# x through GpSimd's queue, high steps in a row and a normalisation in PSUM: a recommender tower on eight cores

## The chip, the cores and the metric

The kernel runs on one Trainium2 chip, on all 8 cores of it, each with its own 256 of the 2048 rows and with all the weights; no core talks to another. The metric is the device time of one execution in microseconds, that of the slowest core. Each core has TensorE (PE in the profile, its weight loads PEld), VectorE (DVE), ScalarE (ACT), GpSimd (POOL) and SyncE (SP), which run side by side and wait for each other by semaphores only.

## The reference, cut to what matters

```python
linear_out = x @ linear_w + linear_b
deep_out = silu(x @ deep1_w + deep1_b)
deep_out = silu(deep_out @ deep2_w + deep2_b)
cross_term = x * (x @ cross_w.T) + cross_b
cross_out = cross_term @ proj_w + proj_b
combined = concatenate([linear_out, deep_out, cross_out], axis=-1)
combined = (combined - bn_mean) * rsqrt(bn_var + 1e-3) * bn_gamma + bn_beta
out = silu(combined @ out_w + out_b)
mu, var = mean(out, -1), mean(square(out - mu), -1)      # biased variance
out = (out - mu) * rsqrt(var + 1e-6) * ln_gamma + ln_beta
```

x is 2048 x 1024, the five inner weights are 1024 x 1024, out_w is 3072 x 1024, all float32.

## The kernel before, in words

**Precision.** Each operand is split in two: a high half, the value rounded to fp32r (ScalarE copies it), and a low half, the rest (VectorE subtracts). A product is high x high, high x low and low x high. Weights and activations both go through this: a chunk of weights is loaded to `w_raw`, ScalarE writes its high half (L417, L425; it counts on `w_hi`), VectorE its low half (L520, L528; it counts on `w_ready`). x is split likewise, block by block, on `x_hi` (L413) and `x_ready` (L515).

**Feature layers.** There are 40 tiles of 128 features x 256 rows, in the order deep1, cross, deep2, proj, linear, 8 each. A tile adds up 8 blocks of 128 inputs. Each block takes a high step (L292: the high weights against both halves of the activations, 512 columns) and a low step (L297: the low weights against the high activations, 256 columns); both have a weight load of their own. Tile t uses PSUM bank t % 8 and chunk t of the weights. From tile 8 on a tile first waits for both halves of its chunk and then alternates low and high steps (`feature_step`).

**The first layer** starts before all its data is there. Its weights come in 17 pieces (`LEAD`), c = 0 to 7: an even c holds the weights of two blocks of x for tiles 0 to 3, an odd c the same blocks for tiles 4 to 7. The pieces of c below 6 take their high steps in a row, then their low steps. x comes in 8 blocks x0 to x7 of 128 KB; each is loaded by SP (L257) just ahead of the piece that needs it first, x0 ahead of c = 0, x1 before its second half, x2 and x3 before the halves of c = 2, x4 and x5 before those of c = 4, x6 and x7 before those of c = 6. All weights go through SP as well (L276, L280). GpSimd loads the small parameters `prm` (L664) at once and makes `scale` and `shift` from them; later it loads the three rows `out_bias`, `ln_gamma`, `ln_beta`.

**Splits ahead.** `w_split` has 6 slots. The chunk that is split with tile t is given by `split_with`: chunks 9, 10 and 11 with tiles 0 to 2, none with tiles 3 to 6, and from tile 7 on chunk t + 5, so chunk 12 with tile 7. ScalarE and VectorE work strictly in order: for tile t ScalarE does the low part of the sum, the high half of the previous tile's value, the split, then the tile's value; VectorE does the total, the previous tile's low half, the split, then the rest.

**Output stage.** 24 blocks of the combined features against out_w, for two blocks of 128 rows (r = 0, 1), in 5 pieces of up to 512 columns (`Z_PIECES`; the pieces of r = 1 are 512, 256 and 256 columns in banks 2, 4 and 5), three matmuls each (L372, L374, L377). Behind the last matmul of a piece come Silu on ScalarE (L507, from PSUM to y in SBUF), the statistics on VectorE (L617, L622), then centring with the mean and ln_gamma (L624, one instruction of 1024 columns), beside it on GpSimd var + eps and its power -0.5 (L693, L694), and the finish with ln_beta (L633) in the pieces that are stored (`STORES`; for r = 1 columns 0 to 256, 256 to 640 and 640 to 1024).

Of the kernel before, what the change touches and what calls it, by code (L numbers as in the profile page):

```python
# [17 lines left out]
ROWS, D = 2048, 1024  # L18
R = ROWS // CORES
RT = R // P  # L20
K = D // P
N = 512
BANKS = 8
Q = 256
WIDE = 4
OUTER = 6
# [6 lines left out]
SPLIT = 6  # L33
AHEAD = SPLIT - 1
# [5 lines left out]
ALU = mybir.AluOpType  # L40
ACT = mybir.ActivationFunctionType
# [8 lines left out]
Z_PIECES = ((0, 0, 512, 0), (0, 512, 1024, 1), (1, 0, 512, 2), (1, 512, 768, 4), (1, 768, 1024, 5))  # L50
# [3 lines left out]
Z_MAIN = Z_PIECES[:3] + (WHOLE,)  # L54


STORES = ((0, 0, 512), (0, 512, 1024), (1, 0, 256), (1, 256, 640), (1, 640, 1024))


X_PIECES = tuple((k, k + 1) for k in range(K))  # L60
# [18 lines left out]
def split_count(c):  # L79

    return sum(piece[0] <= c for piece in LEAD) + max(c + 1 - K, 0)


def rec_tower(nc, x_t, stream, params, rows, out):
    ctx = ExitStack()
    with ctx:  # L86
# [3 lines left out]
        def sem(name):  # L90
# [11 lines left out]
        source = {"deep1": x_split, "cross": x_split, "deep2": h1_split,  # L102
                  "proj": cross_split, "linear": x_split}
        x_raw = sb("x_raw", [P, K, R])
# [8 lines left out]
        y = sb("y", [P, RT, D])  # L113
        out_bias = sb("out_bias", [P, D])
        ln_gamma = sb("ln_gamma", [P, D])
# [9 lines left out]
        stats = sb("stats", [P, RT, D // Q, 6])  # L125
        mv = sb("mv", [P, RT, 2])
        rstd = sb("rstd", [P, RT])
        bank = ctx.enter_context(nc.psum_tensor("bank", [P, 8, N], F32))

        prm_loaded = sem("prm_loaded")  # L130
        x_loaded = [sem(f"x_loaded{i}") for i in range(len(X_PIECES))]
# [7 lines left out]
        x_ready = sem("x_ready")  # L139
        w_hi = sem("w_hi")  # L140
        w_ready = sem("w_ready")
# [15 lines left out]
        silu_z = sem("silu_z")  # L157
        stats_ready = sem("stats_ready")
        mv_ready = sem("mv_ready")
        rstd_ready = sem("rstd_ready")  # L160
        y_centred = sem("y_centred")
# [6 lines left out]
        def z_out(piece):  # L168
            r, lo, hi, b = piece
            return bank[:, b, 0:hi - lo]  # L170
# [19 lines left out]
        def split_with(t):  # L190


            if t < SPLIT + OUTER - K - 1:
                return K + 1 + t
            return t + AHEAD if t + AHEAD >= SPLIT + OUTER else None

        def x_piece_of(k):
            return next(i for i, (lo, hi) in enumerate(X_PIECES) if lo <= k < hi)
# [54 lines left out]
        @block.sync  # L253
        def _(sp):
            def load_x(i):
                lo, hi = X_PIECES[i]
                sp.dma_start(x_raw[:, lo:hi, :], x_t[lo:hi].rearrange("k p r -> p k r")).then_inc(x_loaded[i], 16)  # L257

            def lead_source(i):

                c, lo, hi = LEAD[i]
                if c % 2:
                    pair = stream[WIDE + lo // (2 * P):WIDE + hi // (2 * P), :, c // 2 * 2 * P:(c // 2 + 1) * 2 * P]
                    return pair.rearrange("m p n -> p m n")
                return stream[c // 2, :, lo:hi]

            def lead_target(i):

                return lead(w_raw, i).rearrange("p (m n) -> p m n", n=2 * P) if LEAD[i][0] % 2 else lead(w_raw, i)

            for i, (c, _, _) in enumerate(LEAD):
                for piece in x_with(i):
                    load_x(piece)
                if c >= RAW:
                    sp.wait_ge(w_ready, split_count(c - RAW))
                sp.dma_start(lead_target(i), lead_source(i)).then_inc(lead_loaded[i], 16)  # L276
            for c in range(K, CHUNKS):

                sp.wait_ge(w_ready, split_count(c - RAW))
                sp.dma_start(w_raw[:, c % RAW, :], stream[c]).then_inc(w_loaded[c % RAW], 16)  # L280
            for i, (r, lo, hi) in enumerate(STORES):

                sp.wait_ge(y_final, i + 1)
                sp.dma_start(out[r * P:(r + 1) * P, lo:hi], y[:, r, lo:hi]).then_inc(y_stored, 16)
            sp.wait_ge(y_stored, 16 * len(STORES))


        @block.tensor
        def _(pe):
# [9 lines left out]
            def feature_step(b, hi, lo, act, k):  # L299

                if k == 0:
                    hi_step(b, hi, act, k)
                    return lo_step(b, lo, act, k)
                lo_step(b, lo, act, k)
                return hi_step(b, hi, act, k)
# [43 lines left out]
            for t in range(K, TILES):  # L349
                layer, m = layer_of(t)  # L350

                pe.wait_ge(w_ready, split_count(t))

                wait_bank_read(pe, t - BANKS)
                if m == 0 and layer in ("deep2", "proj"):

                    pe.wait_ge(act_ready, K * (LAYERS.index("deep1" if layer == "deep2" else "cross") + 1))
                hi, lo = (w_split[:, t % SPLIT, h, :].rearrange("p (k f) -> p k f", k=K) for h in range(2))
                for k in range(K):
                    last = feature_step(t % BANKS, hi[:, k, :], lo[:, k, :], source[layer], k)  # L360
                last.then_inc(chunk_done, 1)


# [45 lines left out]
        def _(act):  # L409
# [90 lines left out]
            for i, piece in enumerate(Z_PIECES):  # L500
                r, lo, hi, _ = piece

                if piece in Z_MAIN:
                    act.wait_ge(z_biased, i + 1)
                else:
                    act.wait_ge(z_done, i + 1)
                nc.scalar.activation(y[:, r, lo:hi], z_out(piece), ACT.Silu).then_inc(silu_z, 1)  # L507


        @block.vector  # L510
        def _(dve):
# [101 lines left out]
            def piece_stats(i):  # L613
                r, lo, hi, _ = Z_PIECES[i]
                dve.wait_ge(silu_z, i + 1)
                for at in range(lo, hi, Q):
                    nc.vector.bn_stats(stats[:, r, at // Q, :], y[:, r, at:at + Q]).then_inc(stats_ready, 1)  # L617

            def centre(r):

                dve.wait_ge(stats_ready, D // Q * (r + 1))
                nc.vector.bn_aggr(mv[:, r, :], stats[:, r, :, :].rearrange("p h s -> p (h s)")).then_inc(mv_ready, 1)  # L622
                dve.wait_ge(mv_ready, r + 1)
                nc.vector.scalar_tensor_tensor(out=y[:, r, :], in0=y[:, r, :], scalar=mv[:, r, 0:1],  # L624
                                               in1=ln_gamma[:, :], op0=ALU.subtract,
                                               op1=ALU.mult).then_inc(y_centred, 1)

            def finish(i):

                r, lo, hi = STORES[i]  # L630
                dve.wait_ge(y_centred, r + 1)
                dve.wait_ge(rstd_ready, r + 1)
                nc.vector.scalar_tensor_tensor(out=y[:, r, lo:hi], in0=y[:, r, lo:hi], scalar=rstd[:, r:r + 1],  # L633
                                               in1=ln_beta[:, lo:hi], op0=ALU.mult, op1=ALU.add).then_inc(y_final, 1)


# [18 lines left out]
        def _(pool):  # L655
            links = [0]

            def link(ins):
# [2 lines left out]
                links[0] += 1  # L661
                pool.wait_ge(pool_chain, links[0])

            pool.dma_start(prm[:, :], params).then_inc(prm_loaded, 16)  # L664
            link(nc.gpsimd.memset(exps[:, :], -0.5))
            link(nc.gpsimd.memset(bn_eps[:, :], BN_EPS))
# [71 lines left out]
```

## Time and profile before

| | us |
|---|---|
| three timed runs | 196.41, 196.46, 214.77 |
| median | 196.46 |
| the profiled execution | 195.9 |
| its span on the slowest core (core 7), first to last instruction | 193.9 |
| spans of the eight cores | 192.5 to 193.9 |
| TensorE busy in that span | 184.3 (95%) |

The third run lies far above the two others, which agree within 0.05 us; these two stand for the kernel. The span is that of the core shown; the profiled execution's time is 2.0 us longer than it. TensorE's busy time counts overlapping matmuls as they are modelled, so its pitch is read from start to start.

### The profile page before, as it was taken

How to read it: one execution, taken by the hardware profiler on the slowest of the kernel's cores; microseconds unless marked ns; L12 is line 12 of the kernel's file. 1: busy time of each engine (PE TensorE's matmuls, PEld its weight loads, DVE VectorE, ACT ScalarE, POOL GpSimd, SP SyncE). 2: the span in 40 equal slices, each digit the busy share in tenths (PEclk: the TensorE clock that was granted, in tenths of full speed). 3: DMA queues.
4: the chain of work that ended last, by engine and by line, in shares of the span. 5: the costliest groups of instructions: out<-in, count | busy, mean ns of one | idle time of the engine just before them, and what ended most of it. 6: DMA issues, size and time to landing. Idle time of an engine off the chain costs nothing.

```text
span 193.9 us, 2702 instructions; the slowest of 8 cores (192.5 to 193.9 us)
## 1 busy us (share of the span) xinstructions
PE 184.3 (95%) x974; PEld 158.2 (82%) x974; DVE 129.6 (67%) x201; ACT 111.4 (57%) x192; POOL 14.1 (7%) x24
## 2 busy tenths in 40 slices
PE   7799999999999999999999999999999999999950
PEld 7688888878888888888888888888888888888850
DVE  1277659779999787789876777854543455463684
ACT  3376659798997767689567656843344433421120
POOL 2293000300000000000000000000000000000311
PEclk9999999999999999999999999999999999999996
DMA  3999998999887746457785565578675560000023
GB/s 51 272 289 286 342 317 284 280 251 289 266 235 229 249 173 216 144 186 224 220 283 173 186 212 195 150 236 292 210 206 175 185 198 5 0 0 0 3 108 108
DMA packets 13885, 37.47 MB, mean 193 GB/s; under 512 B 1440, under 2 KB 5152, under 8 KB 13872
## 3 DMA queue, kind: packets, MB, share of 16 engines
q1 hardware_dynamic: 13408, 35.66, 58.6%
q0 software_dynamic: 464, 1.64, 3.6%
q8 instruction: 8, 0.13, 0.3%
q14 instruction: 5, 0.04, 0.1%
HBM read 36.25 MB, written 1.05 MB: 192 GB/s over the span
## 4 chain that ended last, share of the span: by engine, by line
PE 74%; DMA 9%; ACT 4%; DVE 4%; SPq 4%; issue 2%; POOLq 1%; DVEq 0%; POOL 0%; ACTq 0%
PE bank L292 27%; PE bank L297 13%; PE bank L377 11%; PE bank L374 11%; PE bank L372 11%; DMA w_raw<-stream 9%; SPq L276 2%; ACT w_split L425 2%; DVE w_split L528 2%; SPq L257 2%; DVE totals L546 1%; POOLq L86 1%; ACT lows L446 1%; ACT h_split L485 1%; ACT vals L473 1%
## 5 line engine op out<-in xcount | busy, mean ns | idle before, releaser
L528 DVE TENSOR_TENSOR w_split<-w_raw,w_split 128x1024 fp32r<-128x1024 f32 x56 | 68.5, 1224 | 36.8 <-ACT w_split L425 36.7
L425 ACT ACTIVATE w_split<-w_raw 128x1024 fp32r<-128x1024 f32 x56 | 58.8, 1052 | 29.8 <-PE bank L377 28.0
L292 PE MATMUL bank<-x_split,w_split 128*128 128x512 f32 x192 | 63.3, 398 | 1.6 <-ACT w_split L417 1.3
L297 PE MATMUL bank<-x_split,w_split 128*128 128x256 f32 x192 | 45.2, 279 | 0.0
L292 PEld LDWEIGHTS bank<-x_split,w_split 128*128 128x128 f32 x192 | 34.1, 188 | 8.6 <-ACT w_split L417 1.9
L297 PEld LDWEIGHTS bank<-x_split,w_split 128*128 128x128 f32 x192 | 34.4, 188 | 2.6 <-DVE w_split L520 0.3
L292 PE MATMUL bank<-cross_split,w_split 128*128 128x512 f32 x64 | 22.0, 396 | 0.0
L292 PE MATMUL bank<-h_split,w_split 128*128 128x512 f32 x64 | 22.0, 396 | 0.0
L520 DVE TENSOR_TENSOR w_split<-w_raw,w_split 128x512 fp32r<-128x512 f32 (+1 forms) x17 | 11.1, 662 | 9.0 <-ACT w_split L417 8.7
L297 PE MATMUL bank<-cross_split,w_split 128*128 128x256 f32 x64 | 16.5, 279 | 0.0
L297 PE MATMUL bank<-h_split,w_split 128*128 128x256 f32 x64 | 16.5, 279 | 0.0
L417 ACT ACTIVATE w_split<-w_raw 128x512 fp32r<-128x512 f32 (+1 forms) x17 | 10.3, 607 | 9.2 <-DMA w_raw<-stream 8.8
L451 ACT ACTIVATE lows<-bank,shift,scale 128x256 f32<-128x256 f32 x16 | 9.0, 560 | 10.9 <-PE bank L292 10.9
L374 PE MATMUL bank<-w_split,h_split 128*128 128x512 f32 (+1 forms) x38 | 13.5, 356 | 0.0
L372 PE MATMUL bank<-w_split,h_split 128*128 128x512 f32 (+1 forms) x38 | 13.5, 356 | 0.0
L292 PEld LDWEIGHTS bank<-cross_split,w_split 128*128 128x128 f32 x64 | 11.5, 188 | 2.2
L292 PEld LDWEIGHTS bank<-h_split,w_split 128*128 128x128 f32 x64 | 11.5, 188 | 2.2
L377 PE MATMUL bank<-w_split,h_split 128*128 128x512 f32 (+1 forms) x38 | 12.9, 356 | 0.0
L297 PEld LDWEIGHTS bank<-h_split,w_split 128*128 128x128 f32 x64 | 12.1, 189 | 0.7
L297 PEld LDWEIGHTS bank<-cross_split,w_split 128*128 128x128 f32 x64 | 12.1, 188 | 0.7
L374 PE MATMUL bank<-w_split,proj_norm 128*128 128x512 f32 x32 | 12.5, 389 | 0.0
L372 PE MATMUL bank<-w_split,deep_norm 128*128 128x512 f32 x32 | 12.5, 389 | 0.0
(66 smaller groups left out, 229.7 us busy)
## 6 DMA issues: line engine op xcount, KB each, us to landing
w_raw<-stream SPq DMA_DIRECT2D x56, 512.0 KB, 4.6
w_raw<-stream SPq DMA_DIRECT2D x15, 256.0 KB, 7.8
x_raw<-x_t SPq DMA_DIRECT2D x8, 128.0 KB, 6.9
out_bias<-rows POOLq DMA_DIRECT2D x1, 512.0 KB, 6.5
ln_gamma<-rows POOLq DMA_DIRECT2D x1, 512.0 KB, 7.5
ln_beta<-rows POOLq DMA_DIRECT2D x1, 512.0 KB, 10.0
out<-y SPq DMA_DIRECT2D x2, 256.0 KB, 2.1
out<-y SPq DMA_DIRECT2D x2, 192.0 KB, 2.0
```

The source lines that it names most:

```text
L257: sp.dma_start(x_raw[:, lo:hi, :], x_t[lo:hi].rearrange("k p r -> p k r")).then_inc(x_loaded[i], 16)
L276: sp.dma_start(lead_target(i), lead_source(i)).then_inc(lead_loaded[i], 16)
L292: return nc.tensor.matmul(bank[:, b, :], w, act[:, k, :, :].rearrange("p h r -> p (h r)"), start=k == 0, stop=k == K - 1)
L297: return nc.tensor.matmul(bank[:, b, 0:R], w, act[:, k, 0, :], start=False, stop=False)
L372: nc.tensor.matmul(z_out(p), hi, w_hi_part[:, p[1]:p[2]], start=q == first, stop=False, skip_group_check=joins)
L374: nc.tensor.matmul(z_out(p), hi, w_lo_part[:, p[1]:p[2]], start=False, stop=False, skip_group_check=joins)
L377: last = nc.tensor.matmul(z_out(p), lo, w_hi_part[:, p[1]:p[2]], start=False, stop=q in stops or p is WHOLE and q == tail - 1, skip_group_ ...
L417: nc.scalar.activation(lead(w_split[:, :, 0, :], i), lead(w_raw, i), ACT.Copy).then_inc(w_hi, 1)
L425: nc.scalar.activation(w_split[:, c % SPLIT, 0, :], w_raw[:, c % RAW, :], ACT.Copy).then_inc(w_hi, 1)
L451: done = nc.scalar.activation(low, part, ACT.Identity, bias=shift[:, at:at + 1], scale=scale[:, at:at + 1])
L520: nc.vector.tensor_tensor(lead(w_split[:, :, 1, :], i), lead(w_raw, i), lead(w_split[:, :, 0, :], i).bitcast(F32), ALU.subtract).then_inc( ...
L528: nc.vector.tensor_tensor(w_split[:, c % SPLIT, 1, :], w_raw[:, c % RAW, :], w_split[:, c % SPLIT, 0, :].bitcast(F32), ALU.subtract).then_ ...
```

## The change

It has five parts. SP no longer issues x2 to x7. GpSimd issues them as its first work, two by two: x2 once x0 is split, x4 once c = 0 is split, x6 once c = 1 is split (low halves counted on `w_ready`), each odd block right behind the even one, and only then prm. From tile 8 on a tile waits for the high half of its chunk, does its 8 high steps in a row, then waits for the low half and does its 8 low steps. Chunk 12 is split with tile 4 and none with tile 7; chunks from 13 on are split as before. For r = 1 Silu writes its result back into PSUM, the statistics and the centring work there in the three pieces, and the finish reads PSUM and writes y. The stores of r = 1 are the three pieces, 512, 256 and 256 columns, in place of 256, 384 and 384.

```diff
-STORES = ((0, 0, 512), (0, 512, 1024), (1, 0, 256), (1, 256, 640), (1, 640, 1024))
+STORES = ((0, 0, 512), (0, 512, 1024)) + tuple(p[:3] for p in Z_PIECES if p[0] == 1)
...
         def split_with(t):
             if t < SPLIT + OUTER - K - 1:
                 return K + 1 + t
-            return t + AHEAD if t + AHEAD >= SPLIT + OUTER else None
+            if t == WIDE:
+                return SPLIT + OUTER
+            return t + AHEAD if t >= K else None
...
             def load_x(i):
                 lo, hi = X_PIECES[i]
+                if lo > 1:
+                    return
                 sp.dma_start(x_raw[:, lo:hi, :], x_t[lo:hi].rearrange("k p r -> p k r")).then_inc(x_loaded[i], 16)
...
-                pe.wait_ge(w_ready, split_count(t))
+                pe.wait_ge(w_hi, split_count(t))
                 wait_bank_read(pe, t - BANKS)
...
                 for k in range(K):
-                    last = feature_step(t % BANKS, hi[:, k, :], lo[:, k, :], source[layer], k)
+                    nc.tensor.matmul(bank[:, t % BANKS, :], hi[:, k, :],
+                                     source[layer][:, k, :, :].rearrange("p h r -> p (h r)"), start=k == 0, stop=False)
+                pe.wait_ge(w_ready, split_count(t))
+                for k in range(K):
+                    last = nc.tensor.matmul(bank[:, t % BANKS, 0:R], lo[:, k, :], source[layer][:, k, 0, :],
+                                            start=False, stop=k == K - 1)
                 last.then_inc(chunk_done, 1)
...
-                nc.scalar.activation(y[:, r, lo:hi], z_out(piece), ACT.Silu).then_inc(silu_z, 1)
+                to = z_out(piece) if r else y[:, r, lo:hi]
+                nc.scalar.activation(to, z_out(piece), ACT.Silu).then_inc(silu_z, 1)
...
-                    nc.vector.bn_stats(stats[:, r, at // Q, :], y[:, r, at:at + Q]).then_inc(stats_ready, 1)
+                    part = z_out(Z_PIECES[i])[:, at - lo:at - lo + Q] if r else y[:, r, at:at + Q]
+                    nc.vector.bn_stats(stats[:, r, at // Q, :], part).then_inc(stats_ready, 1)
...
-                nc.vector.scalar_tensor_tensor(out=y[:, r, :], in0=y[:, r, :], scalar=mv[:, r, 0:1],
-                                               in1=ln_gamma[:, :], op0=ALU.subtract,
-                                               op1=ALU.mult).then_inc(y_centred, 1)
+                parts = [(z_out(p), p[1], p[2]) for p in Z_PIECES if p[0] == 1] if r else [(y[:, 0, :], 0, D)]
+                for part, lo, hi in parts:
+                    nc.vector.scalar_tensor_tensor(out=part, in0=part, scalar=mv[:, r, 0:1], in1=ln_gamma[:, lo:hi],
+                                                   op0=ALU.subtract, op1=ALU.mult).then_inc(y_centred, 1)
...
                 r, lo, hi = STORES[i]
-                dve.wait_ge(y_centred, r + 1)
+                part = z_out(Z_PIECES[i]) if r else y[:, r, lo:hi]
+                dve.wait_ge(y_centred, i if r else 1)
                 dve.wait_ge(rstd_ready, r + 1)
-                nc.vector.scalar_tensor_tensor(out=y[:, r, lo:hi], in0=y[:, r, lo:hi], scalar=rstd[:, r:r + 1],
+                nc.vector.scalar_tensor_tensor(out=y[:, r, lo:hi], in0=part, scalar=rstd[:, r:r + 1],
                                                in1=ln_beta[:, lo:hi], op0=ALU.mult, op1=ALU.add).then_inc(y_final, 1)
...
+            for i, (lo, hi) in enumerate(X_PIECES):
+                if lo < 2:
+                    continue
+                if lo == 2:
+                    pool.wait_ge(x_ready, 1)
+                elif lo % 2 == 0:
+                    pool.wait_ge(w_ready, split_count(lo // 2 - 2))
+                pool.dma_start(x_raw[:, lo:hi, :], x_t[lo:hi].rearrange("k p r -> p k r")).then_inc(x_loaded[i], 16)
             pool.dma_start(prm[:, :], params).then_inc(prm_loaded, 16)
```

## Rows read from the trace of the kernel before

**Rows 1.** Spans of all cores, with TensorE's mean granted clock.

```profile
core 6: 192.5 us, clock 0.994
core 7: 193.9 us, clock 0.991
```

**Rows 2.** Timeline of core 7, first 25 us: start, duration, instruction, count, idle before.

```profile
1.25 0.70 POOL L664 DMA_DIRECT2D prm<-params  x1 [0.80 <-POOLq L731]
...
4.04 1.63 SPq L257 DMA_DIRECT2D x_raw<-x_t  x1
...
10.06 2.02 DVE L520 TENSOR_TENSOR w_split<-w_raw,w_split 128x512 fp32r<-128x512 f32 x3 [0.47 <-ACT w_split L417]
...
11.57 1.08 PE L292 MATMUL bank<-x_split,w_split 128*128 128x512 f32 x4
...
19.98 1.09 PE L292 MATMUL bank<-x_split,w_split 128*128 128x512 f32 x4
```

**Rows 3.** Timeline of core 6, the first high steps of c = 1.

```profile
9.97 1.20 PE L292 MATMUL bank<-x_split,w_split 128*128 128x512 f32 x4
```

**Rows 4.** Stretches of core 7; the last two columns are DMA share and GB/s.

```profile
3.00:4.00 1.00, 1.00 (x7) 1.00 (x7) 0.43 (x1) 0.36 (x1) 0.00 (x0) 1.00 0.93 56
...
7.00:8.00 1.00, 0.64 (x3) 0.48 (x4) 0.43 (x1) 0.31 (x1) 0.00 (x0) 1.00 1.03 361
```

**Rows 5.** DMA issues: count, size of each, median us from issue to landing.

```profile
x_raw<-x_t SPq DMA_DIRECT2D x8, 128.0 KB, 6.9
...
ln_beta<-rows POOLq DMA_DIRECT2D x1, 512.0 KB, 10.0
...
prm<-params POOLq DMA_DIRECT2D x1, 68.0 KB, 6.8
```

**Rows 6.** Timeline of core 7, ScalarE: Silu of tile 0.

```profile
30.16 0.51 ACT L473 ACTIVATE vals<-totals,prm 128x256 f32<-128x256 f32 x1 [0.41 <-DVE totals L546]
```

**Rows 7.** Timeline of core 7 around tile 12.

```profile
39.42 0.63 PE L292 MATMUL bank<-x_split,w_split 128*128 128x512 f32 x2
...
41.63 1.23 DVE L528 TENSOR_TENSOR w_split<-w_raw,w_split 128x1024 fp32r<-128x1024 f32 x1 [0.50 <-ACT w_split L425]
...
42.91 0.50 PE L292 MATMUL bank<-x_split,w_split 128*128 128x512 f32 x1 [0.32 <-DVE w_split L528]
...
45.59 0.63 PE L292 MATMUL bank<-x_split,w_split 128*128 128x512 f32 x2
...
48.37 0.63 PE L292 MATMUL bank<-x_split,w_split 128*128 128x512 f32 x2
```

**Rows 8.** Waits of core 4: waiter, releaser, us in total, times, longest.

```profile
PEld bank L292 <- DVE w_split L528: 1.4, 1, 1.4
```

**Rows 9.** Chain of core 7 in the output stage: start, us, what.

```profile
122.39 0.45 PE bank L377 x2
...
186.77 0.12 PE bank L374
186.89 0.13 PE bank L377
```

**Rows 10.** Timeline of core 7, the end, with both powers on GpSimd.

```profile
183.24 0.57 POOL L694 TENSOR_TENSOR rstd<-rstd,exps 128x1 f32<-128x1 f32 x1
...
188.22 1.31 DVE L624 SCALAR_TENSOR_TENSOR y<-y,mv,ln_gamma 128x1024 f32<-128x1024 f32 x1
...
188.53 1.40 POOL L694 TENSOR_TENSOR rstd<-rstd,exps 128x1 f32<-128x1 f32 x1
...
190.04 1.54 DVE L633 SCALAR_TENSOR_TENSOR y<-y,rstd,ln_beta 128x256 f32<-128x256 f32 x3 [0.51 <-POOL rstd L694]
```

**Rows 11.** Groups by line and shape: busy us, mean ns of one, idle before.

```profile
L417 ACT ACTIVATE w_split<-w_raw 128x512 fp32r<-128x512 f32 x15 | 9.5, 633 | 4.6 <-DMA w_raw<-stream 4.2
...
L551 DVE SCALAR_TENSOR_TENSOR vals<-bank,scale,lows 128x256 f32<-128x256 f32 x16 | 7.7, 482 | 3.2 <-ACT lows L451 3.2
...
L633 DVE SCALAR_TENSOR_TENSOR y<-y,rstd,ln_beta 128x256 f32<-128x256 f32 x1 | 0.5, 485 | 0.5 <-POOL rstd L694 0.5
```

## Prediction

> **What bounds the kernel now.** I read the spans of the cores first. The slowest core sets the time, and core 7 is 1.4 us behind core 6 at about the same clock [rows 1], so what differs between cores counts in full. I then read core 7 in order of time and asked at each stage which engine waits. From 11.57 us TensorE runs without a break on the first layer: six groups of four high and four low steps in 8.41 us, 1.402 us a group, up to 19.98 us [rows 2]. After that it stops once only, at tile 12 (below), until its last matmul ends at 187.02 us [rows 9]. So the time has three parts: when the continuous run begins, the pitch of the matmuls, and what follows the last one.
>
> The beginning waits for transfers. c = 1, where the continuous run begins, starts at 11.57 us on core 7 [rows 2] and at 9.97 us on core 6 [rows 3]. That 1.60 us is all of the difference between the two cores and 0.2 us more. Between 3 and 4 us the DMA engines are 93% busy and move 56 GB/s [rows 4]: a few packets hold them. prm, 68 KB, takes 6.8 us to land, as long as the median x block of 128 KB [rows 5]. Whether prm's packets cause the hold or share it, this trace does not say.
>
> **The change part by part.**
>
> *x and prm.* SP loses six issues of x, the first of them the one at 4.04 us that took 1.63 us [rows 2]. SP's time I cost at nothing: behind it stand the issues of w, and these wait for the DMA engines, which are busy [rows 4]; if those had room, w would come earlier by up to the time of the issues. On GpSimd's queue six issues at about 0.70 us each (that of prm) [rows 2] now stand ahead of prm, with three waits. Behind these waits stand prm, three memsets and the chain that makes scale and shift. x2 and x3 go out when x0 is split on VectorE. x4 and x5 wait for the third split of w, the first of the three in the row at 10.06 us, so 10.75 us; x6 and x7 for the fifth, 12.08 us [rows 2]. prm then goes out near 14 us and lands, by its own 6.8 us [rows 5], near 21 us, 13 us later than now. ScalarE first needs it for tile 0's Silu at 30.16 us [rows 6]. The scale chain behind it moves by the same 13 us; it is asked for at tile 16, four tiles behind tile 12 at 42.91 us [rows 7]. So the late prm costs nothing; its cover is the first layer, and without that it would cost up to the 13 us.
>
> What is gained or lost is the order of bytes at the start. Gone are prm's 68 KB. New there are x2 and x3, 256 KB, which used to queue behind c = 1 and now come through a second queue beside it. Bound from below: core 7 becomes as good as core 6, -1.6 us. Bound from above: prm was innocent and the 188 KB net push c = 1 back; at the 361 GB/s of the eighth microsecond [rows 4] that is +0.5 us. The middle is -0.55 us; I take -0.8 us, nearer the gain, since a microsecond at 56 instead of 361 GB/s costs 305 KB, more than the 188 KB that are added.
>
> One rule speaks against this part: the Trainium skill (DMA: Bandwidth & Descriptors, section "Issuing engines are not separate DMA queues") has transfers issued by any engine end on the same 16 DMA engines and interleave there, so that another issuing engine saves issue time only. By that rule the start would gain nothing from the second queue as such, which is case (c) below. The trace does not decide it: prm on GpSimd's queue and x on SP's land equally late.
>
> *Chunk 12 at tile 4.* TensorE's tiles are 2.78 us apart (45.59 to 48.37 us, the second matmul of each of these rows begins a tile). Tile 11 begins 0.23 us behind 39.42 us, so tile 12 should begin at 42.43 us; it begins at 42.91 us, when VectorE has split chunk 12, from 41.63 us on [rows 7]. That is 0.48 us on core 7; on core 4, which is earlier, the weight load waited 1.4 us [rows 8]. Split behind tile 4, chunk 12 is ready some 3 us earlier and the stop is gone. What moves in its place: tiles 5 to 7 and then chunk 13's split stand behind it on ScalarE and VectorE. One split costs them about 1.2 us at tile 4, and they have it back at tile 7, where none is left, but for some 0.4 us, as VectorE's half holds the totals of tiles 5 and 6. Chunk 13's low half then comes up to 0.4 us late for tile 13; the new order of waits hides this, as a tile needs its low half only behind eight high steps (1.9 us). Taken: -0.5 us on core 7, with 0 and -1.4 us as ends.
>
> *High steps in a row.* Each of 32 tiles now has 8 high steps, a wait, 8 low steps. The count is the same and the wait is long fulfilled, so the pitch is what matters. Now it is 2.78 us a tile [rows 7]. The nearest row is the first layer's groups of four and four, with the same kind of operands and a wait between: twice 1.402 us, 2.80 us. The output stage has rows of one kind, 0.45 us for two of 512 columns and 0.12 us for one of 256 [rows 9]: eight of each give 8 x 0.225 + 8 x 0.12 = 2.76 us. Above, no row bounds it; I take the same distance on the other side of the nearest row, 2.84 us. Over 32 tiles these are +0.6, -0.6 and +1.9 us. I take the nearest row, +0.6 us, the one part that I expect to cost.
>
> *Normalisation in PSUM.* For the second row block Silu writes PSUM in place, the statistics read it, the centring is three instructions (512, 256, 256 columns) and the finish reads PSUM and writes y. One input in PSUM changes little: 256 columns take 482 ns so and 485 ns from SBUF alone [rows 11]. Silu's write into PSUM has no row; I bound it by a tenth of a microsecond either way and take none. Three instructions for 1024 columns take 1.54 us (the finish) and one takes 1.31 us (the centring) [rows 10]: +0.23 us on VectorE. The finish has three pieces of 1024 columns before and after, 1.54 us.
>
> But GpSimd ends last there. Its pow takes 0.57 us at 183.24 us, while VectorE does nothing, and 1.40 us at 188.53 us, beside the centring that ends at 189.53 us [rows 10]. It ends 0.40 us behind the centring, so it seems to stand while VectorE reads two SBUF operands. With the first operand in PSUM that reason is gone: pow would end near 189.1 us, ahead of the centring at 188.22 + 1.54 = 189.76 us. The finish starts there and ends at 191.30 us, now 190.04 + 1.54 = 191.58 us: -0.28 us, and -0.1 us for the last store, 128 KB instead of 192 KB. If GpSimd still stands, pow ends at 189.76 + 0.40 = 190.16 us, and the tail is 0.2 us longer. I take -0.4 us.
>
> The Trainium skill has this as a rule (SBUF — State Buffer, section "Who interferes with whom"): a VectorE instruction with two SBUF inputs contends with a GpSimd instruction that reads SBUF, one with a single SBUF input does not. By that rule the tail is the -0.4 us; the trace shows the first half of it, 1.40 against 0.57 us, and has no row for the second.
>
> **The sum.** On core 7: -0.8 (start) - 0.5 (tile 12) + 0.6 (rows) - 0.4 (tail) = -1.1 us. The profiled execution took 195.9 us, of which 193.9 us are span; that makes 194.8 us. The two runs shown that agree, 196.41 and 196.46 us, lie 0.5 us above the profiled one, so the forecast is 195.3 us. A measurement of this kernel tells about 2%, 3.9 us, from no change.
>
> **The rivals.** (a) *The pitch falls to that of the output stage and the start is won in full:* -0.6 for +0.6 and -1.6 for -0.8, 193.3 us. For it: the output stage holds its pitch over 65 us. Against it: no row with these operands shows it. (b) *Slower: x4 comes too late through GpSimd.* TensorE wants c = 4 at 19.98 us [rows 2]. In front of it ScalarE splits the block and the weights, each in at most 0.63 us [rows 11], so x4 has to land by 18.7 us; issued at 10.75 us it has 7.9 us. prm took 6.8 us, but ln_beta, third in a row on GpSimd's queue, 10.0 us [rows 5]. From 7.9 us on TensorE stands; at 10 us it stands 2.0 us, and the splits behind x4 with it, as ScalarE works in order. With no gain at the start that is 195.3 + 0.8 + 2.0 = 198.1 us. Against it: ln_beta is four times as large. (c) *The start is not won:* x2 and x3 take from c = 1 what prm gives back, 196.1 us; the words "paced by the splits" are then without effect. (d) *GpSimd still stands in the tail:* 195.3 + 0.6 = 195.9 us.
>
> **How the numbers follow.** Forecast 0.45, (a) 0.13, (b) 0.14, (c) 0.18, (d) 0.10. The range leaves out the far half of (a) and of (b): 193.4 to 197.4 us. Faster by over 2% (below 192.5 us) needs (a) and 0.8 us more, 0.03; slower by over 2% (above 200.4 us) needs (b) at twice its price, 0.02; within 2%, 0.95.
>
> **What would show it.** Start: c = 1 near 10.8 us on the slowest core, and x4 landed before 18.7 us. Tile 12: no wait for its split, and chunk 13's low half there before the ninth step. Rows: tiles 2.80 us apart. Tail: GpSimd's pow of the second block near 0.6 us, the finish without idle time before it, and some 6.5 us from the last matmul to the end where there are 6.9 us now. I am wrong if the tiles come closer than 2.78 us, if ScalarE waits for x behind c = 3, or if c = 1 starts later than 11.6 us on the slowest core.

## The result and the profile after

The changed kernel takes 195.34 us (median of four runs, 195.16 to 195.46) against 196.44 us for the kernel before on the same chip: a ratio of 0.9926, 95% interval 0.9897 to 0.9955. The interval lies below 1, so a small gain is there; by the 2% bound it is no change. The forecast was 195.3 us. The sum behind it holds less well than the time: two of its four terms missed, in opposite directions. A few runs lie far above the others of their kernel (here the 214.77 us of the kernel before, in the experiments seven of 199 us and more): ratios and means over runs leave them out, medians don't.

The profiled run took 195.3 us. The spans of its fastest and slowest core, with TensorE's mean granted clock, to be read beside [rows 1]:

```profile
core 5: 191.6 us, clock 0.993
...
core 7: 193.3 us, clock 0.993
```

**The start.** The timeline of core 7, in the columns of [rows 2]:

```profile
5.62 0.54 POOL L691 DMA_DIRECT2D x_raw<-x_t  x1
...
10.43 1.06 POOL L691 DMA_DIRECT2D x_raw<-x_t  x2 [4.27 <-DVE w_split L534]
...
10.99 1.08 PE L299 MATMUL bank<-x_split,w_split 128*128 128x512 f32 x4
...
12.04 1.06 POOL L691 DMA_DIRECT2D x_raw<-x_t  x2 [0.55 <-DVE w_split L534]
...
13.10 0.53 POOL L692 DMA_DIRECT2D prm<-params  x1
...
22.27 1.32 ACT L430 ACTIVATE w_split<-w_raw 128x512 fp32r<-128x512 f32 x2 [1.97 <-DMA w_raw<-stream]
...
22.95 1.19 PE L299 MATMUL bank<-x_split,w_split 128*128 128x512 f32 x4 [0.59 <-ACT w_split L430]
```

c = 1 starts at 10.99 us, where it started at 11.57 us: 0.58 us won. GpSimd issues x and then prm in the order that the change asks for. Then c = 5 stands: it starts at 22.95 us, 0.59 us idle. Before, it started without a stop:

```profile
22.78 1.09 PE L292 MATMUL bank<-x_split,w_split 128*128 128x512 f32 x4
```

The gain of c = 1 is gone and 0.17 us more. The chain of work that ended last (start, us, what) says why:

```profile
8.21 14.03 DMA w_raw<-stream
22.27 0.64 ACT w_split L430
22.95 1.19 PE bank L299 x4
```

SP issued this first piece of chunk 5 at 8.21 us, and it landed at 22.25 us; before, it was issued at 11.07 us and landed at 19.89 us. So SP, without the issues of x2 to x5, came to it 2.86 us earlier, and it landed 2.36 us later (mean of the cores: 21.25 us, before 19.64 us). x6, x7 and prm, 324 KB, now land ahead of it by 19.48, 20.90 and 21.18 us on this core; in the kernel before x6 and x7 landed behind it, at 20.86 and 22.75 us, and prm far ahead, at 8.03 us. From 16 to 20 us the DMA engines are full at 308 GB/s, so 324 KB are 1.1 us, an estimate that covers less than half of the 2.36 us. More bytes of pieces that land later are moved meanwhile too: by 22.25 us the engines moved some 5.2 MB, and what had landed is 4.0 MB; before, by 19.89 us, 4.5 and 3.7 MB. How the engines share their time between the two queues these traces do not show. The same landing of chunk 5 is on the chain of four of the eight cores.

x4 comes later too, at 17.89 us where it landed at 15.43 us, and ScalarE waits for it behind c = 3, which the prediction names as a sign of being wrong:

```profile
17.91 0.42 ACT L426 ACTIVATE x_split<-x_raw 128x256 fp32r<-128x256 f32 x1 [1.07 <-DMA x_raw<-x_t]
```

On core 2 this wait is 2.8 us. On core 7 TensorE does not stand for it; c = 4 follows c = 3 without a stop. The page's DMA issues (count, KB each, median us to landing) beside [rows 5]:

```profile
w_raw<-stream SPq DMA_DIRECT2D x15, 256.0 KB, 11.1
x_raw<-x_t POOLq DMA_DIRECT2D x6, 128.0 KB, 7.6
```

An x block through GpSimd's queue lands no sooner after its issue, 7.6 us, than one through SP's did, 6.9 us [rows 5].

The stretches of core 7 in the columns of [rows 4], two of them:

```profile
3.00:4.00 1.00, 1.00 (x7) 1.00 (x6) 0.00 (x0) 0.26 (x1) 0.00 (x0) 1.00 0.27 9
4.00:5.00 1.00, 1.00 (x6) 1.00 (x6) 0.42 (x1) 0.16 (x1) 0.08 (x1) 1.00 0.06 22
```

On this core the hold at the start is still there, with prm not yet issued: 9 and 22 GB/s, and the engines that were 93% busy before [rows 4] are busy 27% and 6% of the time. So a hold needs no prm. But core 7 is the extreme: in the fourth microsecond the eight cores now move 9 to 138 GB/s, 78 on the mean, where they moved 5 to 56, 33 on the mean. Whether prm deepens the hold the experiments have to say.

**Tile 12 and the rows.** TensorE's timeline on core 7:

```profile
39.87 2.00 PE L368 MATMUL bank<-x_split,w_split 128*128 128x512 f32 x8
41.70 1.12 PE L372 MATMUL bank<-x_split,w_split 128*128 128x256 f32 x8
42.66 2.00 PE L368 MATMUL bank<-x_split,w_split 128*128 128x512 f32 x8
...
45.45 2.00 PE L368 MATMUL bank<-x_split,w_split 128*128 128x512 f32 x8
...
120.87 0.40 PE L385 MATMUL bank<-w_split,deep_norm 128*128 128x512 f32 x1
```

Tile 11's eight high steps and eight low steps, the high steps of tiles 12 and 13, and the first matmul of the output stage. Tile 12 begins 2.79 us behind tile 11, without a stop, 0.25 us earlier than before [rows 7] although tile 11 began 0.22 us later (39.87 against 39.65 us). Tiles 12 to 39 take (120.87 - 42.66) / 28 = 2.793 us each. Before, a tile of the same kind and the start of the output stage stood here:

```profile
51.18 0.63 PE L292 MATMUL bank<-x_split,w_split 128*128 128x512 f32 x2
...
121.31 0.39 PE L372 MATMUL bank<-w_split,deep_norm 128*128 128x512 f32 x1
```

The second matmul of the rows at 45.59, 48.37 [rows 7] and 51.18 us begins a tile: one tile took 2.78 us and the next 2.81 us, and so on in turn (2.777 and 2.817 us). From tile 14, at 48.60 us, on the mean was (121.31 - 48.60) / 26 = 2.797 us; counted from tile 12 it is 2.800 us, since that tile took 2.92 us behind its stop. So the new order is 0.004 us a tile shorter, 0.1 us over 32 tiles.

On core 2, VectorE's split of chunk 13 (L542) and TensorE's tile 13 (L368):

```profile
43.80 1.23 DVE L542 TENSOR_TENSOR w_split<-w_raw,w_split 128x1024 fp32r<-128x1024 f32 x1
...
44.33 0.86 PE L368 MATMUL bank<-x_split,w_split 128*128 128x512 f32 x3
```

The low half is ready at 45.03 us, 0.7 us behind the tile's start, and nobody waits: it is wanted only behind the high steps. Between 32 and 45 us no core has a stop; before, five of them stood there, at tile 12.

**The end.** Core 7 beside [rows 10]:

```profile
186.31 0.28 PE L390 MATMUL bank<-w_split,h_split 128*128 128x256 f32 x1
...
187.79 1.54 DVE L642 SCALAR_TENSOR_TENSOR bank<-bank,mv,ln_gamma 128x512 f32<-128x512 f32 x3
...
188.10 0.55 POOL L722 TENSOR_TENSOR rstd<-rstd,exps 128x1 f32<-128x1 f32 x1
189.24 1.53 DVE L651 SCALAR_TENSOR_TENSOR y<-bank,rstd,ln_beta 128x512 f32<-128x512 f32 x3
```

The pow takes 0.55 us in place of 1.40 us and is done before the centring; the finish follows the centring without idle time. From the last matmul's start to the last finish's end it is 4.46 us on every core, 4.85 us before. At the span's end 0.31 us of these 0.39 us are left (mean of the cores); behind the finish the kernel is 0.08 us slower.

### The profile page after: what moved, and what is told of

Its sections match the earlier page's. It is cut to its first block, busy times and chain, and to the rows that moved or that the text cites. A ratio compares the mean times of both kernels' runs of the same rounds, so it can differ in the third digit from the quotient of the medians.

```text
span 193.3 us, 2704 instructions; the slowest of 8 cores (191.6 to 193.3 us)
## 1 busy us (share of the span) xinstructions
PE 184.0 (95%) x974; PEld 159.0 (82%) x974; DVE 129.6 (67%) x203; ACT 110.8 (57%) x192; POOL 16.4 (8%) x30
## 4 chain that ended last, share of the span: by engine, by line
PE 85%; DMA 7%; SPq 4%; DVE 2%; issue 1%; ACT 1%; DVEq 0%
PE bank L368 30%; PE bank L372 16%; PE bank L385 11%; PE bank L390 11%; PE bank L387 11%; DMA w_raw<-stream 7%; SPq L283 3%; PE bank L299 3%; PE bank L304 1%; DVE y L651 1%; DVE bank L642 1%; SPq L264 0%; ACT w_split L430 0%; DVE stats L632 0%; DVEq L88 0%
## 5 line engine op out<-in xcount | busy, mean ns | idle before, releaser
L542 DVE TENSOR_TENSOR w_split<-w_raw,w_split 128x1024 fp32r<-128x1024 f32 x56 | 68.5, 1224 | 35.3 <-ACT w_split L438 35.2
L368 PE MATMUL bank<-x_split,w_split 128*128 128x512 f32 x128 | 32.0, 392 | 0.0
L368 PEld LDWEIGHTS bank<-x_split,w_split 128*128 128x128 f32 x128 | 23.1, 189 | 4.1
L299 PE MATMUL bank<-x_split,w_split 128*128 128x512 f32 x64 | 19.3, 400 | 1.6 <-ACT w_split L430 1.6
L372 PEld LDWEIGHTS bank<-x_split,w_split 128*128 128x128 f32 x128 | 17.5, 190 | 1.2
L372 PE MATMUL bank<-x_split,w_split 128*128 128x256 f32 x128 | 17.8, 282 | 0.0
L534 DVE TENSOR_TENSOR w_split<-w_raw,w_split 128x512 fp32r<-128x512 f32 (+1 forms) x17 | 11.1, 662 | 7.5 <-ACT w_split L430 7.4
L368 PE MATMUL bank<-h_split,w_split 128*128 128x512 f32 x64 | 16.0, 392 | 0.0
L368 PE MATMUL bank<-cross_split,w_split 128*128 128x512 f32 x64 | 16.0, 392 | 0.0
L299 PEld LDWEIGHTS bank<-x_split,w_split 128*128 128x128 f32 x64 | 11.1, 188 | 3.8 <-ACT w_split L430 2.1
L721 POOL TENSOR_TENSOR rstd<-mv,ln_eps 128x1 f32<-128x1 f32 x2 | 1.4, 702 | 146.7 <-DVE mv L637 146.7
L368 PEld LDWEIGHTS bank<-h_split,w_split 128*128 128x128 f32 x64 | 11.5, 189 | 2.1
L368 PEld LDWEIGHTS bank<-cross_split,w_split 128*128 128x128 f32 x64 | 11.5, 189 | 2.1
L387 PE MATMUL bank<-w_split,deep_norm 128*128 128x512 f32 x32 | 12.5, 389 | 0.0
L385 PE MATMUL bank<-w_split,deep_norm 128*128 128x512 f32 x32 | 12.5, 389 | 0.0
## 6 DMA issues: line engine op xcount, KB each, us to landing
w_raw<-stream SPq DMA_DIRECT2D x15, 256.0 KB, 11.1
```

The costliest lines, as they stand in the source:

```text
L299: return nc.tensor.matmul(bank[:, b, :], w, act[:, k, :, :].rearrange("p h r -> p (h r)"), start=k == 0, stop=k == K - 1)
L368: nc.tensor.matmul(bank[:, t % BANKS, :], hi[:, k, :], source[layer][:, k, :, :].rearrange("p h r -> p (h r)"), start=k == 0, stop=False)
L372: last = nc.tensor.matmul(bank[:, t % BANKS, 0:R], lo[:, k, :], source[layer][:, k, 0, :], start=False, stop=k == K - 1)
L385: nc.tensor.matmul(z_out(p), hi, w_hi_part[:, p[1]:p[2]], start=q == first, stop=False, skip_group_check=joins)
L387: nc.tensor.matmul(z_out(p), hi, w_lo_part[:, p[1]:p[2]], start=False, stop=False, skip_group_check=joins)
L534: nc.vector.tensor_tensor(lead(w_split[:, :, 1, :], i), lead(w_raw, i), lead(w_split[:, :, 0, :], i).bitcast(F32), ALU.subtract).then_inc( ...
```

## The experiments

*Theory 1* is the prediction's: the start is won by sending prm late and x through a second queue. *Theory 2*: the hold isn't prm's, and the x blocks and prm that now come ahead take from c = 5 what c = 1 gains. The kernels ran in three groups, each beside the kernel before. "Core" is the mean span of all cores over the runs. The last three columns come from the profiled run, as means of eight cores. "c = 1" is the time at which TensorE begins c = 1. "Start" is the time at which it would have begun the first layer, had it run from there to tile 11 without a stop: the start of tile 11 less 16 groups of 1.402 us and three tiles (2.793 us each with steps in rows, else 2.800 us). "Stop" is what tiles 11 to 13 take beyond that.

| kernel | median us | ratio to before, 95% | core us | c = 1 us | start us | stop us |
|---|---|---|---|---|---|---|
| first pair: before | 196.44 | | | 10.57 | 7.88 | 0.48 |
| after | 195.34 | 0.9926 (0.9897, 0.9955) | 192.70 | 10.31 | 8.21 | 0 |
| group 1: before | 195.87 | | 193.10 | | | |
| e1, after, x by SP | 195.02 | 0.9963 (0.9938, 0.9988) | 192.43 | 10.70 | 8.01 | 0 |
| e2, before + x part | 195.77 | 1.0007 (0.9969, 1.0046) | 192.92 | 10.67 | 8.25 | 0.23 |
| e3, before + prm late | 195.86 | 1.0009 (0.9981, 1.0037) | 193.11 | 10.09 | 7.38 | 0.80 |
| e4, after, x one by one | 194.62 | 0.9930 (0.9911, 0.9950) | 192.12 | 9.97 | 7.73 | 0 |
| group 2: before | 196.00 | | 193.18 | | | |
| e5, before + rows | 195.65 | 0.9976 (0.9952, 1.0001) | 193.05 | 10.68 | 7.95 | 0.31 |
| e6, before + split at 4 | 195.56 | 0.9990 (0.9956, 1.0025) | 193.05 | 10.62 | 8.14 | 0.34 |
| e7, before + PSUM | 195.89 | 0.9989 (0.9964, 1.0015) | 192.92 | 10.17 | 7.59 | 0.45 |
| e8, after, three pieces in SBUF | 195.02 | 0.9945 (0.9922, 0.9969) | 192.28 | 10.15 | 7.88 | 0 |
| group 3: before | 196.75 | | 193.87 | | | |
| e9, after | 195.39 | 0.9934 (0.9908, 0.9959) | 192.73 | 10.16 | 8.41 | 0 |
| e10, after, x one by one | 195.18 | 0.9926 (0.9903, 0.9949) | 192.61 | 10.24 | 8.20 | 0 |
| e11, after, x by SP, prm late | 194.70 | 0.9916 (0.9883, 0.9949) | 192.23 | 10.22 | 7.79 | 0.01 |
| e12, as e1 | 195.66 | 0.9938 (0.9918, 0.9958) | 192.74 | 10.62 | 8.21 | 0.09 |

The kernel before itself has medians from 195.87 to 196.75 us, so kernels are compared inside a group. Start differs by 0.2 to 0.5 us between two traces of one kernel (after and e9; e1 and e12; e4 and e10): a single one decides nothing below that.

**e1 and e12, the changed kernel with x and prm as before.** e12 is the same kernel again.

```diff
-                if lo > 1:
-                    return
...
-            for i, (lo, hi) in enumerate(X_PIECES):
...
             pool.dma_start(prm[:, :], params).then_inc(prm_loaded, 16)
```

> The changed kernel with its first part undone: SP issues all of x in the old places, prm goes out at once. Theory 1 (the prediction: the start is won, 0.8 us, because prm is out of the way and x has a queue of its own): 0.8 us slower than the changed kernel's 195.34 us, so 196.1 us. Theory 2 (read from the two traces: the hold of the DMA engines at 3 to 5 us has nothing to do with prm, and x4 to x7 running ahead take from c = 5 what c = 1 gains): no slower than the changed kernel, 195.1 to 195.5 us, with no wait of TensorE at c = 4 or c = 5.

> The changed kernel with all of x by SyncE and the parameters by GpSimd at once, both as in the kernel before. Against the kernel with the parameters late it prices the parameters alone, now that chunk 12 no longer stops TensorE: Theory 1 0.8 us slower than the changed kernel, Theory 2 0 to 0.4 us less than the changed kernel and 0.2 to 0.5 us more than the kernel with late parameters. A rival (the parameters' place is worth nothing): level with it within 0.1 us.

Undoing the part costs nothing at the start: 8.01 and 8.21 us, against 8.21, 8.41 and (e8) 7.88 us with it. Core means agree in group 3 (192.74 and 192.73 us). Theory 1's 0.8 us isn't there. Theory 2 holds for e1 and not for e12, whose median is 0.3 us above e9's and 1.0 us above e11's; the rival that prm's place is worth nothing missed too.

**e2, x part alone in the kernel before.**

```diff
+                if lo > 1:
+                    return
...
+            for i, (lo, hi) in enumerate(X_PIECES):
...
             pool.dma_start(prm[:, :], params).then_inc(prm_loaded, 16)
```

> The kernel before with the first part alone: x2 to x7 through GpSimd's queue, then prm. Theory 1: 0.8 us faster than before's 196.43 us, 195.6 us. Theory 2: within 0.3 us of before, with c = 1 earlier and TensorE waiting for the weights of c = 4 or c = 5 by 0.3 to 0.8 us on most cores.

The ratio shows no gain, and the core mean is 0.18 us lower: alone, the part wins next to nothing. In its trace, of a run of 197.99 us, core 0 ends 2.3 us or more behind the others; those seven have a mean start of 7.81 us, so the 8.25 us say little.

**e3, the kernel before with prm late alone.**

```diff
+            pool.wait_ge(w_ready, split_count(1))
             pool.dma_start(prm[:, :], params).then_inc(prm_loaded, 16)
```

> The kernel before with prm alone moved: GpSimd issues it once the fifth piece of weights is split; x stays on SP. Theory 1 (prm's packets hold the DMA engines at the start): the first piece of c = 0 lands 1 to 2 us earlier, 195.6 us. Theory 2 (the hold is not prm's): the engines are held at 3 to 5 us as before, the slowest core begins c = 1 after 11 us, within 0.3 us of 196.43 us.

Start falls to 7.38 us, the lowest of all, and the time doesn't move, as the stop grows to 0.80 us. Neither theory foresaw this: the first piece of c = 0 lands no earlier than before (5.67 us on the mean of the cores, 5.48 us before), against theory 1, and no core begins c = 1 after 10.66 us, against theory 2. The chain that ended last on its slowest core, core 1:

```profile
15.81 11.50 DMA w_raw<-stream
27.34 1.07 ACT w_split L425
28.43 1.23 DVE w_split L528
29.65 0.35 DVE totals L546
...
41.50 1.24 DVE w_split L528
42.78 0.50 PE bank L292
```

c = 1 starts at 10.27 us on this core, 1.30 us ahead of core 7 before [rows 2], and tile 12 at 42.78 us, only 0.13 us ahead of it [rows 7]. The stop at tile 12 is the end of a chain of ScalarE and VectorE that begins with the landing of the first whole chunk, chunk 8, at 27.3 us. On core 7 before, that chunk landed at 27.5 us, so the landing hardly follows TensorE's start, and a won start is waited away there.

**e4 and e10, the changed kernel with x4 to x7 one by one.** e10 is the same kernel again, beside e9.

```diff
-                elif lo % 2 == 0:
-                    pool.wait_ge(w_ready, split_count(lo // 2 - 2))
+                elif lo >= 4:
+                    pool.wait_ge(w_ready, 2 * lo - 5)
```

> The changed kernel with x4, x5, x6 and x7 let go one by one, at the third, fifth, seventh and ninth split of weights, instead of two at the third and two at the fifth. Theory 1 (x is best early): no gain, 195.3 us or up to 0.5 us slower as x5 and x7 come later. Theory 2 (x early is what delays c = 5): the first piece of c = 5 lands 0.5 to 1.5 us earlier, TensorE's wait there (0.2 to 0.7 us) is gone, 194.8 us.

> The changed kernel with x blocks 4 to 7 issued one by one, each when the second-last weight piece before it has been split, instead of two at a time early. Theory 1 (the start was won in full by taking x off SyncE's queue and the parameters late): no difference from the changed kernel, within 0.2 us. Theory 2 (blocks 4 to 7 and the parameters land ahead of the sixth weight chunk, and chunk 5 pays for it): 0.4 to 0.7 us less than the changed kernel, the wait of 0.64 us that core 7 shows at chunk 5.

e4 came to 194.62 us, near Theory 2's 194.8 us. In group 3 the gain over e9 is 0.2 us, less than Theory 2 asked; the core mean falls by 0.12 us. The first piece of chunk 5 lands at 19.58 us on the mean of the cores, where it is 21.10 us in e9, with SP's issues as early (8.23 and 8.28 us): the early x blocks are what makes it late, as Theory 2 says. But the wait only changed its name. Waits of core 7 of e10, 12 to 32 us (waiter, releaser, us in total, times, longest):

```profile
ACT x_split L426 <- DMA x_raw<-x_t: 8.0, 6, 1.7
PEld bank L299 <- ACT w_split L430: 1.2, 2, 0.8
```

Now ScalarE waits for x, and the splits of weights behind it. Pacing moves the late transfer about.

**e9, the changed kernel again.**

> The changed kernel itself, beside three kernels that differ from it at the start alone, all on one chip. Expected of both theories: 0.7 to 1.1 us below the kernel before on the same chip, as measured first (195.34 against 196.44 us). It is the base line of this group; Theory 2 makes it the slowest of the four.

Core 7 shows the wait at c = 5 in full. In the chain:

```profile
8.38 13.93 DMA w_raw<-stream
```

In TensorE's timeline:

```profile
23.02 1.20 PE L299 MATMUL bank<-x_split,w_split 128*128 128x512 f32 x4 [1.64 <-ACT w_split L430]
```

This core was early at c = 1 and stood 1.64 us at c = 5, which it began at the same time as the late core 7 of the first trace. Against before the kernel gains 1.4 us here, more than the 0.7 to 1.1 us expected, and it is not the slowest of its group, which is e12.

**e11, x by SP as before, prm late, all else changed.**

```diff
-                if lo > 1:
-                    return
...
-            for i, (lo, hi) in enumerate(X_PIECES):
...
+            pool.wait_ge(w_ready, split_count(1))
             pool.dma_start(prm[:, :], params).then_inc(prm_loaded, 16)
```

> The changed kernel with all of x issued by SyncE, as before, and the parameters by GpSimd once both halves of chunk 0 are split. Theory 1: the queue of x matters, so this is 0.3 to 0.8 us slower than the changed kernel. Theory 2: what helps the start is that the parameters go late, and the queue of x is worth nothing: 0.4 to 0.7 us less than the changed kernel, level with the one-by-one kernel, and no waits at chunks 4 and 5.

It is the fastest of its group at the median, 0.7 us below the changed kernel and 1.0 us below e12, which differs by prm's place alone. GpSimd issues prm behind the fifth split of weights, at 11 to 12 us. Two of its six runs (195.68 and 196.04 us) lie above all of e9's, so the medians alone don't settle it; the mean over 48 spans, 192.23 against 192.73 us, and the start say the same. On its slowest core, core 1, and on cores 0, 5 and 6, TensorE has no wait from 12 to 32 us. The page's DMA issues:

```profile
w_raw<-stream SPq DMA_DIRECT2D x15, 256.0 KB, 8.8
x_raw<-x_t SPq DMA_DIRECT2D x8, 128.0 KB, 7.5
```

The first weights land 8.8 us after their issue, not 11.1 us; e12 has the same 8.8 us with prm at once, so this goes with x on SP's queue. Theory 1, which had this kernel slower than the changed one, missed. Theory 2's gain of 0.4 to 0.7 us came, but not its reasons: e10 is 0.5 us slower, and the hold is not free of prm. With prm at once (before, e1, e5, e6, e7, e12) the cores move 24 to 78 GB/s on the mean in the fourth microsecond, with prm late or behind x (the other eight) 58 to 112 GB/s. Two pairs of this group price the parts: with x on SP a late prm is worth 0.5 us of core mean (e11 against e12); with prm late, x through GpSimd costs 0.5 us (e9 against e11; prm goes out some 1 us later in e9).

**e5, rows alone.** Both halves are still waited for first.

```diff
-                    last = feature_step(t % BANKS, hi[:, k, :], lo[:, k, :], source[layer], k)
+                    nc.tensor.matmul(bank[:, t % BANKS, :], hi[:, k, :], ...
+                for k in range(K):
+                    last = nc.tensor.matmul(bank[:, t % BANKS, 0:R], lo[:, k, :], ...
```

> The kernel before with the order of steps alone: each tile from 8 on waits for both halves as before, then does 8 high steps and 8 low steps. Theory 1 (the first layer's pitch holds in rows of eight): 2.81 us a tile, 0.6 us slower than 196.43 us. Theory 2 (the first steps of a row have the first layer's pitch, the later ones the output stage's): 2.789 us a tile, 0.2 us faster; the stop at tile 12 stays.

The pitch is 2.793 us here too, nearer to Theory 2's 2.789 than to Theory 1's 2.81 us, the stop stays, and the time, 0.9976 (0.9952 to 1.0001), is no slower.

**e6, chunk 12 at tile 4 alone.**

```diff
-            return t + AHEAD if t + AHEAD >= SPLIT + OUTER else None
+            if t == WIDE:
+                return SPLIT + OUTER
+            return t + AHEAD if t >= K else None
```

> The kernel before with chunk 12 split at tile 4 alone, steps alternating and both halves waited for. Theory 1 (the prediction): the stop at tile 12 goes, but chunk 13's low half is up to 0.4 us late, so tile 13 stops on the early cores (1 and 4 of the trace before) and only a part of the 0.5 us is won, 196.2 us. Rival (the split orders keep up): no stop at tile 13 either, 195.9 us.

Half of the cores still stand 0.3 to 0.9 us, now at tile 13, as the prediction's reading had it. Core 4, VectorE's split of chunk 13 and TensorE's tile 13:

```profile
42.90 1.23 DVE L530 TENSOR_TENSOR w_split<-w_raw,w_split 128x1024 fp32r<-128x1024 f32 x1
...
44.19 0.50 PE L294 MATMUL bank<-x_split,w_split 128*128 128x512 f32 x1 [0.55 <-DVE w_split L530]
```

The stop moves from chunk 12 to chunk 13's low half. In the changed kernel core 2 has that half late by 0.7 us without a stop, so here the order of the waits is what the other part needs.

**e7, PSUM part alone, and e8, the changed kernel with that part's three pieces but y in SBUF.** Of e7 the centring is shown, of e8 what stands in place of its PSUM operands:

```diff
-                nc.vector.scalar_tensor_tensor(out=y[:, r, :], in0=y[:, r, :], ...
+                parts = [(z_out(p), p[1], p[2]) for p in Z_PIECES if p[0] == 1] if r else ...
+                for part, lo, hi in parts:
```

```diff
-                to = z_out(piece) if r else y[:, r, lo:hi]
+                to = y[:, r, lo:hi]
...
-                parts = [(z_out(p), p[1], p[2]) for p in Z_PIECES if p[0] == 1] if r else ...
+                parts = [(y[:, 1, p[1]:p[2]], p[1], p[2]) for p in Z_PIECES if p[0] == 1] if r else ...
```

> The kernel before with the normalisation of the second row block in PSUM and its three stores alone. Theory 1: GpSimd's pow takes 0.55 us beside the centring, the last finish ends 0.3 to 0.4 us earlier behind the last matmul, 196.0 us. Rival (VectorE's three centring pieces cost what GpSimd gives back, or the 256-column stores land later): no gain, 196.4 us.

> The changed kernel with the second row block's normalisation in SBUF again, but in the new three pieces and with the new stores. Theory 1 (VectorE's two SBUF operands hold GpSimd up): pow takes 1.4 to 1.7 us and ends some 0.4 us behind the last centring piece, the tail is 0.4 to 0.6 us longer than the changed kernel's, 195.9 us. Rival (shorter centring instructions let GpSimd in between them): pow ends before the third piece, the tail within 0.1 us of the changed kernel's, 195.4 us.

e7 has the changed kernel's tail, 4.46 us to the last finish; its core mean falls by 0.26 us and its median by 0.11 us. e8's core 7:

```profile
187.61 1.56 DVE L642 SCALAR_TENSOR_TENSOR y<-y,mv,ln_gamma 128x512 f32<-128x512 f32 x3
...
187.92 0.87 POOL L722 TENSOR_TENSOR rstd<-rstd,exps 128x1 f32<-128x1 f32 x1
189.10 1.53 DVE L651 SCALAR_TENSOR_TENSOR y<-y,rstd,ln_beta 128x512 f32<-128x512 f32 x3
```

With both operands in SBUF, but in three instructions, pow takes 0.87 us and still ends ahead of the centring. The tail to the last finish is 4.51 us: 0.34 of the 0.39 us come from cutting the instruction, 0.05 us from PSUM.

## Why the time was right and two of its terms were not

**Start: -0.8 us foreseen, +0.2 us found** on core 7 at tile 11; no gain over the traces either. The failed step is "I take -0.8 us, nearer the gain". Its sign for c = 1 on core 7 was right (10.99 us, 10.8 us foreseen), but it followed the bytes to c = 1 only; the order of x6, x7 and prm ahead of chunk 5 was left out, and the core pays there. SP's time, costed at nothing or at a gain, belongs to the same step: SP came to chunk 5 2.86 us earlier, and it landed 2.36 us later. Over the traces c = 1 and start are 10.32 and 8.19 us with x two by two on GpSimd (after, e2, e8, e9), 10.56 and 7.96 us with x on SP and prm at once (before, e1, e5, e6, e7, e12), 10.16 and 7.58 us with x on SP and prm late (e3, e11). So prm late is worth some -0.4 us, and x on GpSimd some +0.6 us, all of it behind c = 1 but 0.2 us; single traces of a kind lie up to 0.6 us apart, and the timed pairs of group 3 say 0.5 us for each. Case (c) named the outcome; the price was paid at c = 5, not at c = 1. Case (b) did not come as priced: x4 landed at 17.89 us on core 7, ahead of 18.7 us, though ScalarE waited for it. The rule of the Trainium skill that the prediction set against itself (DMA: Bandwidth & Descriptors, section "Issuing engines are not separate DMA queues") is borne out here: 7.6 us to land through GpSimd's queue, 7.5 us (e11) through SP's.

**Tile 12: -0.5 us foreseen, -0.6 us found** on core 7. From tile 11 to tile 13 it was 39.65 to 45.82 us, and is 39.87 to 45.45 us, 0.59 us less. That chunk 13's low half would be late and hidden by the order of the waits is shown by core 2 and, from the other side, by e6.

**Rows: +0.6 us foreseen, -0.1 us found.** The failed step is the base, "Now it is 2.78 us a tile", read from a single pair of rows. The tiles took 2.78 and 2.82 us in turn, and the pair showed a short one; the mean was 2.797 us. The new pitch, 2.793 us, lies between the two rows that bounded it and close to the one taken.

**Tail: -0.4 us foreseen, -0.3 us found** as the mean of the cores, -0.2 us on core 7 (-0.39 us to the last finish, which was foreseen at -0.28 us; the 0.1 us for the smaller last store did not come). Pow near 0.6 us and no idle time before the finish were as foreseen, but PSUM is not the reason needed: e8 does nearly the same from SBUF. The Trainium skill's rule on two SBUF inputs (SBUF — State Buffer, section "Who interferes with whom") agrees with 0.55 us from PSUM against 0.87 us (e8); 0.87 against 1.40 us is the length of the instruction.

**The sum** on core 7 is +0.22 (to tile 11) - 0.59 (to tile 13) - 0.07 (to the output stage) - 0.20 (behind the last matmul) = -0.6 us, as the spans say, where -1.1 us was foreseen. The other 0.5 us are in the runs: the profiled run of before lay 0.5 us below its median, that of after at its median. The median fell by the 1.1 us foreseen. That is luck: the start was 1.0 us worse than foreseen and the rows 0.7 us better, and the runs gave the rest. The gain comes from the other parts, as it stays with the first one undone: the core mean falls by 0.67 us in e1 and 1.13 us in e12, and by 0.13, 0.13 and 0.26 us for rows, chunk 12 and PSUM alone (e5, e6, e7). For the changed kernel in group 3 it fell by 1.14 us, about twice what this pair of traces shows; there is no trace of the kernel before from that group, so what made the difference stays open. Part of the median's fall is the slowest core: in group 3 the cores' spans have a standard deviation of 0.79 us before and 0.51 us after (e9). What narrowed them isn't settled by these runs: no single part, alone, moved the median by more than 0.44 us.

## What to carry to other kernels

Where the DMA engines are full, follow each reordered byte to every later consumer, not to the first one: what one chunk gains, another pays. A gain ahead of an existing stop is waited away there (e3), so remove the stop before pricing the start; parts that each measure as nothing may need each other. Take a pitch over many periods, as neighbouring ones can differ in turn, look at a hold on all cores and not on the slowest alone, and when an instruction of one engine blocks another, try cutting it before moving its operands.

## What the runs showed of the hardware

On core 7 of the changed kernel the DMA engines move 9 and 22 GB/s between 3 and 5 us with five transfers of SP issued by 3 us and prm not; cores 5 and 6 of e3 and e11 have 12 to 18 GB/s in the fourth microsecond. The mean of eight cores there is 24 to 78 GB/s in the six kernels that issue prm at once, 58 to 112 GB/s in the eight that issue it late. What holds them stays open. GpSimd's pow on one column takes 0.55 us beside a centring from PSUM, 0.87 us beside three short ones from SBUF, 1.40 us beside one long one [rows 10]. Feature tiles of alternating low and high steps took 2.777 and 2.817 us in turn, tiles of eight high and eight low steps 2.793 us each.
